# Layer 1's down bias as TensorE products in a two-layer conditioned block

**Profile.** One profiled execution on the slowest core, in us unless ns is written; L12 is line 12 of the kernel. 1 busy time (PEld: TensorE's weight loads), 2 busy tenths in 40 slices (PEclk: granted clock), 3 DMA queues, 4 the chain that ended last, 5 costly groups with the idle time before them and its releaser, 6 DMA issues.

```text
span 92.7 us, 1747 instructions
## 1 busy us (share of the span) xinstructions
PE 86.7 (94%) x584; PEld 75.9 (82%) x584; DVE 58.6 (63%) x161; ACT 63.4 (68%) x142; POOL 60.1 (65%) x74
## 2 busy tenths in 40 slices
PE   5999999989999999689999999999999999999960
PEld 3788795679889689469898998989989888999950
DVE  1489988593967973995895779630772505524660
ACT  2666888995997899918999997977387079500000
POOL 3056866487965899979989949999850294053100
PEclk9999999999999999999999999999999999999997
DMA  1999997249999900000000000030212020003422
GB/s 18 362 361 393 400 318 224 72 105 290 415 399 422 394 18 7 0 0 4 0 0 0 7 0 0 0 113 0 113 42 78 0 111 2 0 0 113 166 95 78
DMA packets 5565, 11.87 MB, mean 128 GB/s; under 512 B 742, under 2 KB 1446, under 8 KB 5558
## 3 DMA queue, kind: packets, MB, share of 16 engines
q1 hardware_dynamic: 5270, 11.50, 34.9%
q10 hardware_dynamic: 288, 0.28, 0.9%
HBM read 9.65 MB, written 2.13 MB: 127 GB/s over the span
## 4 chain that ended last, share of the span: by engine, by line
PE 57%; DMA 10%; DVE 9%; SPq 8%; POOL 6%; issue 6%; ACT 1%; POOLq 0%; ACTq 0%
DMA w_up<-in_ff_w_dram 10%; PE ps_down L747 8%; PE ps_up L714 8%; PE ps_down L748 8%; PE ps_down L749 8%; PE ps_up L710 7%; PE ps_up L709 7%; POOL xres L641 4%; PE ps_tr L697 3%; DVE norm_lo L428 3%; SPq L224 3%; SPq L220 2%; DVE stats L408 2%; DVE h_lo L436 1%; SPq L231 1%
## 5 line engine op out<-in xcount | busy, mean ns | idle before, releaser
L641 POOL TENSOR_TENSOR xres<-xres,branch 128x512 f32<-128x512 f32 x14 | 18.0, 1301 | 12.3 <-DVE branch L446 12.3
L747 PE MATMUL ps_down<-w_down_hi,h_hi 128*128 128x256 f32 x80 | 23.0, 288 | 0.4 <-DVE h_lo L436 0.4
L318 ACT ACTIVATE ps_up<-ps_up,up_bias 128x256 f32<-128x256 f32 x48 | 19.3, 464 | 5.6 <-PE ps_up L714 5.6
L436 DVE TENSOR_TENSOR h_lo<-ps_up,h_hi 128x512 fp32r<-128x512 f32 x24 | 15.5, 682 | 12.0 <-ACT h_hi L325 12.0
L748 PE MATMUL ps_down<-w_down_lo,h_hi 128*128 128x256 f32 x80 | 22.6, 283 | 0.0
L749 PE MATMUL ps_down<-w_down_hi,h_lo 128*128 128x256 f32 x80 | 22.6, 283 | 0.0
L634 POOL TENSOR_TENSOR xres<-xres,gate 128x512 f32<-128x512 f32 x16 | 20.4, 1301 | 0.2 <-DMA gate<-gate_scratch 0.2
L709 PE MATMUL ps_up<-norm_hi,w_up_lo 128*128 128x512 f32 x44 | 17.8, 404 | 0.0
L408 DVE BATCH_NORM_STATS2 stats<-xres 128x6 f32<-128x256 f32 x32 | 11.8, 416 | 9.3 <-POOL xres L641 6.5
L710 PE MATMUL ps_up<-norm_hi,w_up_hi 128*128 128x512 f32 x44 | 17.3, 392 | 0.0
L298 ACT ACTIVATE xhat<-xres,mean_rstd,rstd 128x256 f32<-128x256 f32 x28 | 14.8, 621 | 3.2 <-POOL mean_rstd L614 3.1
(11 more groups left out here) (74 smaller groups left out, 105.6 us busy)
## 6 DMA issues: line engine op xcount, KB each, us to landing
gate<-gate_scratch SPq DMA_DIRECT2D x8, 512.0 KB, 7.9
xres<-in_x_dram SPq DMA_DIRECT2D x8, 256.0 KB, 5.3
out_dram<-xres SPq DMA_DIRECT2D x6, 256.0 KB, 2.0
ada_sb<-in_ada_w_dram SPq DMA_DIRECT2D x5, 256.0 KB, 6.0
w_up<-in_ff_w_dram SPq DMA_DIRECT2D x1, 512.0 KB, 9.1
w_down<-in_ff_w_dram SPq DMA_DIRECT2D x1, 512.0 KB, 6.0
out_dram<-xres SPq DMA_DIRECT2D x4, 128.0 KB, 1.7
ada_sb<-in_ada_w_dram ACTq DMA_DIRECT2D x1, 256.0 KB, 4.1
```

The lines of the kernel that those rows point to most:

```text
L318: act.activation(area, area, (ACT.Gelu, ACT.Gelu_apprx_tanh)[n], bias=up_bias[n][:, m, b:b + 1]).then_inc(gelu_done, 1)
L436: dve.tensor_tensor(h_lo[:, i % 2, m, :], ps_up[bank(i, m)][:, :], h_hi[:, i % 2, m, :].bitcast(F32), ALU.subtract).then_inc(h_lo_ready, 1)
L641: pool.tensor_tensor(dst, dst, branch[:, i % 2, hb, :, :], ALU.add).then_inc(residual_done, 1)
L747: pe.matmul(dst, h_hi[:, i % 2, m, rows], w_down_hi[n][:, m, :], start=(m == 0), stop=False)
```

**Old kernel.**

| what | value |
|---|---|
| median of 3 runs | 96.97 us (95.36 to 97.26) |
| profiled execution, its own time | 94.87 us |
| its span in the profile | 92.7 us |
| TensorE products busy | 86.7 us (94%) |
| ScalarE busy | 63.4 us (68%) |
| GpSimd busy | 60.1 us (65%) |
| VectorE busy | 58.6 us (63%) |
| `add_bias` on GpSimd (L634) | 16 operations of 1301 ns |
| `add_branch` on GpSimd (L641) | 14 operations of 1301 ns |
| GpSimd's low part of layer 2's `w_up` (L619), 128x1024 | 2.39 us |
| gates spread from DRAM | 8 transfers of 512 KB |

**Task.**

```python
emb = dot(silu(t), ada_w) + ada_b
shift_msa, scale_msa, gate_msa, shift_mlp, scale_mlp, gate_mlp = split(emb, 6)
norm = ln(x) * (1.0 + scale_msa) + shift_msa
h = gelu(dot(norm, ssm_w1) + ssm_b1)              # hidden 256
x = x + gate_msa * (dot(h, ssm_w2) + ssm_b2)
norm2 = ln(x) * (1.0 + scale_mlp) + shift_mlp
hf = gelu_tanh(dot(norm2, ff_w1) + ff_b1)         # hidden 512
x = x + gate_mlp * (dot(hf, ff_w2) + ff_b2)
```

**Modification.** Layer 1's down bias is no longer added to `xres`. Before each down product of layer 1, TensorE sums the bias into the same accumulator: a weight of 1/8 times eight equal rows of `b2` high parts and eight of low parts. VectorE makes these parts. The rows come by small transfers into buffers that GpSimd zeroes. Layer 1's gates are spread without their bias rows, from a scratch of their own. VectorE's gate products and statistics, and GpSimd's low part of layer 2's `w_down`, change their places.

```diff
+            def load_row_bias():
+                sp.wait_ge(rows_zeroed, 3)
+                for j in range(SLOTS):
+                    sp.dma_start(row_bias[SLOT * j:SLOT * j + B, :], row_biases[j:j + 1].to_broadcast([B, D])
+                                 ).then_inc(row_bias_loaded, 16)
+
+            def load_down_biases():
+                sp.dma_start(down_bias[SLOT:SLOT + B, :], ff_b2.rearrange("(a f) -> a f", a=1).to_broadcast([B, D])
+                             ).then_inc(down_bias_loaded, 16)
+                for j in range(SLOTS):
+                    sp.dma_start(b2_rows[SLOT * j:SLOT * j + B, :], b2.rearrange("(a f) -> a f", a=1).to_broadcast([B, D])
+                                 ).then_inc(b2_loaded, 16)
...
-            load_rows(row_bias, row_biases, row_bias_loaded)
-            load_rows(down_bias, down_biases, down_bias_loaded)
+            load_row_bias()
             load_w(w_up[1], ff_w1, w_up_loaded[1])
             load_x(6)
             load_x(7)
-            store_gates(0)
-            store_gates(1)
+            load_down_biases()
+            sp.wait_ge(gates_ready, 1)
+            sp.dma_start(gate_scratch0, gate_rows[0:B, 0, :]).then_inc(gates_stored[0], 16)
             spread_gates(0)
             spread_gates(1)
+            sp.wait_ge(gated_bias_ready, 1)
+            sp.dma_start(gate_scratch1, gate_rows[SLOT:SLOT + B, :, :]).then_inc(gates_stored[1], 16)
             load_w(w_down[1], ff_w2, w_down_loaded[1])
             spread_gates(2)
             spread_gates(3)
...
+            act.wait_ge(eighths_set, 1)
+            act.activation(eighths_r[:, :], eighths[:, :], ACT.Identity).then_inc(eighths_ready, 1)
             split_weight(w_up_hi[0], w_up[0], w_up_loaded[0], w_up_hi_ready[0])
...
+            def parts_of_b2():
+                dve.wait_ge(b2_loaded, 16 * SLOTS)
+                dve.tensor_copy(b2_parts[:, :], b2_rows[:, :]).then_inc(b2_hi_ready, 1)
+                dve.wait_ge(b2_hi_ready, 1)
+                for low in (SLOT, 3 * SLOT):
+                    rows = slice(low, low + SLOT)
+                    dve.tensor_tensor(b2_parts[rows, :], b2_rows[rows, :], b2_parts[rows, :].bitcast(F32), ALU.subtract
+                                      ).then_inc(b2_parts_ready, 1)
...
             dve.tensor_copy(w_up_hi[1][:, :, :], w_up[1][:, :, :]).then_inc(w_up_hi_ready[1], 1)
+            parts_of_b2()
             split_h(0, 0)
             split_h(0, 1)
...
             rows_of_shift()
+            apply_gate(0, 0)
             split_norm(2, 0)
             split_norm(2, 1)
             up_bias_of(1)
+            apply_gate(0, 1)
             split_h(1, 0)
             split_h(1, 1)
-            apply_gate(0, 0)
-            apply_gate(0, 1)
 
             ln_stats(4, whole)
             split_norm(3, 0)
             split_norm(3, 1)
             apply_gate(1, 0)
+            apply_gate(1, 1)
             split_h(2, 0)
             split_h(2, 1)
-            apply_gate(1, 1)
-
-            ln_stats(5, whole)
+
             split_norm(4, 0)
             split_norm(4, 1)
             apply_gate(2, 0)
+            apply_gate(2, 1)
             split_h(3, 0)
             split_h(3, 1)
-            apply_gate(2, 1)
+            ln_stats(5, whole)
...
+            pool.memset(row_bias[:, :], 0.0).then_inc(rows_zeroed, 1)
+            pool.memset(down_bias[:, :], 0.0).then_inc(rows_zeroed, 1)
+            pool.memset(b2_rows[:, :], 0.0).then_inc(rows_zeroed, 1)
...
             ln_scales(3)
-            add_bias(0)
             add_branch(0, 0)
             add_branch(0, 1)
+            split_weight(w_down_lo[1], w_down[1], w_down_hi[1], w_down_hi_ready[1], w_down_lo_ready[1])
             ln_scales(4)
-            add_bias(1)
             add_branch(1, 0)
             add_branch(1, 1)
-            add_bias(2)
             ln_scales(5)
             add_branch(2, 0)
             add_branch(2, 1)
-            split_weight(w_down_lo[1], w_down[1], w_down_hi[1], w_down_hi_ready[1], w_down_lo_ready[1])
             ln_scales(6)
-            add_bias(3)
...
+            def down_bias_product(hb):
+                rows = slice(2 * SLOT * hb, 2 * SLOT * (hb + 1))
+                pe.matmul(ps_down[hb][:, :, :], eighths_r[rows, :],
+                          b2_parts[rows, :].rearrange("p (a f) -> p a f", a=1).to_broadcast([2 * SLOT, CT, D]),
+                          start=True, stop=False, tile_position=(2 * SLOT * hb, 0))
+
             def down(i, hb):
-                if i > 0:
+                if i == 0:
+                    down_bias_product(hb)
+                elif i < NG and hb == 0:
+                    pe.wait_ge(gated, half_count(i - 1, HALVES - 1))
+                    for half in range(HALVES):
+                        down_bias_product(half)
+                elif i >= NG:
                     pe.wait_ge(gated, half_count(i - 1, hb))
...
             pe.wait_ge(up_bias_ready, 1)
+            pe.wait_ge(b2_parts_ready, 2)
+            pe.wait_ge(eighths_ready, 1)
             down(0, 0)
```

More of the change, by code:

```diff
@@ L23, in conditioned_block_kernel @@
     w2: bass.AP,
-    down_biases: bass.AP,
+    b2: bass.AP,
+    ff_b2: bass.AP,
     ff_w1: bass.AP,
     ff_w2: bass.AP,
-    gate_scratch: bass.AP,
+    gate_scratch0: bass.AP,
+    gate_scratch1: bass.AP,
     out: bass.AP,
@@ L99, in conditioned_block_kernel @@
         down_bias = sb("down_bias", [2 * SLOT, D])
+        b2_rows = sb("b2_rows", [P, D])
+        b2_parts = sb("b2_parts", [P, D], F32R)
+        eighths = sb("eighths", [P, P])
+        eighths_r = sb("eighths_r", [P, P], F32R)
         gate_rows = sb("gate_rows", [P, 2, D])
         shift_rows = sb("shift_rows", [P, P])
-        gate = sb("gate", [P, 2 * B, 2, D])
+        gate0 = sb("gate0", [P, B, D])
+        gate1 = sb("gate1", [P, B, 2, D])
         table_probe = sb("table_probe", [P, 3])
@@ L152, in conditioned_block_kernel @@
         gated_bias_ready = sem("gated_bias_ready")
+        rows_zeroed = sem("rows_zeroed")
+        b2_loaded = sem("b2_loaded")
+        b2_hi_ready = sem("b2_hi_ready")
+        b2_parts_ready = sem("b2_parts_ready")
+        eighths_set = sem("eighths_set")
+        eighths_ready = sem("eighths_ready")
         stats_done = sem("stats_done")
@@ L213, in cols_of, with gate_of_half @@
             return slice(HT * hb, HT * (hb + 1))
+        def gate_of_half(i, hb):
+            b = HALVES * group_of(i) + hb
+            return gate0[:, b:b + 1, :] if i < NG else gate1[:, b, 0:1, :]
         block = ctx.enter_context(nc.Block())
@@ L228, in load_w @@
                 sp.dma_start(dst[:, :, :], w).then_inc(signal, 16)
[L230 to L236, removed]
-            def spread_gates(i):
[L239 to L244, removed]
+            def load_row_bias():
[3 more added lines that the diff above has]
+                                 ).then_inc(row_bias_loaded, 16)
@@ new lines, in load_down_biases @@
+            def load_down_biases():
[4 more added lines that the diff above has]
+                                 ).then_inc(b2_loaded, 16)
+            def spread_gates(i):
+                b = HALVES * group_of(i)
+                if i < NG:
+                    sp.wait_ge(gates_stored[0], 16)
+                    dst, src = gate0[:, b:b + HALVES, :], gate_scratch0[b:b + HALVES]
+                    dst, src = dst.rearrange("p b f -> p (b f)"), src.rearrange("(a b) f -> a (b f)", a=1)
+                else:
+                    sp.wait_ge(gates_stored[1], 16)
+                    dst, src = gate1[:, b:b + HALVES, :, :], gate_scratch1[b:b + HALVES]
+                    dst, src = dst.rearrange("p b w f -> p (b w f)"), src.rearrange("(a b) w f -> a (b w f)", a=1)
+                sp.dma_start(dst, src.to_broadcast([P, src.shape[1]])).then_inc(gates_loaded[i], 16)
@@ L444, in apply_gate @@
                     dve.wait_ge(gates_loaded[i], 16)
-                row = HALVES * i + hb
                 dve.tensor_tensor(branch[:, i % 2, hb, :, :], ps_down[hb][:, :, :],
-                                  gate[:, row, 0:1, :].to_broadcast([P, CT, D]), ALU.mult).then_inc(gated, 1)
+                                  gate_of_half(i, hb).to_broadcast([P, CT, D]), ALU.mult).then_inc(gated, 1)
             def bias_of(col, chunks):
@@ L484, in rows_of_modulations @@
             def rows_of_modulations():
-                dve.wait_ge(row_bias_loaded, 16)
+                dve.wait_ge(row_bias_loaded, 16 * SLOTS)
                 dve.wait_ge(rows_summed, 1)
                 dve.tensor_tensor(gate_rows[:, 0, :], ps_rows, row_bias[:, :], ALU.add).then_inc(gates_ready, 1)
+            def parts_of_b2():
[6 more added lines that the diff above has]
+                                      ).then_inc(b2_parts_ready, 1)
             def rows_of_shift():
@@ L496, in _ @@
             dve.memset(cond_silu[:, :, :], 0.0).then_inc(cond_zeroed, 1)
+            dve.memset(eighths[:, :], 1.0 / B).then_inc(eighths_set, 1)
             ln_stats(0, first_half)
```

(34 more changed lines are left out.)

**Predicted.** With TensorE gapless from about 41 us, the time was set by when layer 2's first up product gets through, plus TensorE's added work. Terms -1.2 - 0.6 - 0.3 + 0.8 + 0.9 = -0.4 us; forecast 96.5 us, range 94.7 to 98.0.

**Outcome.** Change in run time: +6.8%.

| | before | after |
|---|---|---|
| median of 4 runs, us | 96.66 (95.36 to 97.26) | 102.03 (101.66 to 104.0) |
| ratio after to before, 95% interval | | 1.068 [1.063, 1.074] |
| profiled execution, its own time and span, us | 94.87, 92.7 | 101.96, 99.9 |
| GpSimd busy, us | 60.1 | 51.2 |
| TensorE products busy, us | 86.7 | 91.6 |

The kernel became 6.8% slower. GpSimd has 9 us less to do, as meant, and the time still grew: by 6.5 us by the ratio.

A forecast was written before the change was run, and what follows sets the result against it.

The forecast's parts named there:

- Three short operations and their handshakes cost about 0.8 us: VectorE making the b2 parts between the cast of w_up and h_lo, on the first down product's chain: +0.8 us.
- The wait for norm_lo goes: gain 1.2 us: Layer 2's start: TensorE no longer stands for norm_lo of run 4, as VectorE's run 5 statistics move behind it: -1.2 us.
- the stretch that the prediction called gapless: TensorE from about 41 us to the end of the last down product, claimed to have no gap.
- Those scales at 32 to 33 us, as before: Scales of run 4, now behind GpSimd's low part of w_down (about 2.4 us): expected at 32 to 33 us, unchanged.
- Eight products of 0.23 us are 1.8 us, of which 0.9 us show: TensorE's added bias products, each priced like an up product: 1.8 us in all, +0.9 us of it showing.
- w_up lands perhaps 0.3 us sooner: w_up's landing at 17.4 us comes perhaps 0.3 us sooner, as the bias rows shrink from 192 KB to 72 KB.
- The strongest way to the other side: b2 rows, issued last, land about 1.5 us after w_up; VectorE holds up h_lo and everything behind it: 98.3 us.

The follow-up runs named there:

- run 5: Not a follow-up run: a numbered part of the kernel's own work, in layer 2; its up products began at 48.27 us before, 55.31 us in the changed kernel.
- run 4: Not a follow-up run: a numbered part of the kernel's own work, in layer 2; its first up product began at 37.52 us before, 43.40 us in the changed kernel.
- run 7: Not a follow-up run: a numbered part of the kernel's own work; its transposes began at 66.01 us before, 73.16 us in the changed kernel.

**Why the prediction was wrong.**

The forecast was 96.5 us, no real change; the kernel took 102.03 us, 6.8% more. The main cause is one VectorE instruction in the wrong company: the cast that makes the high parts of b2. It was put between the cast of `w_up` and h_lo of run 0, on the chain to the first down product, and it ran while GpSimd worked on two SBUF-to-SBUF operations in a row. It took 3.15 us where it takes 0.29 us alone. With nothing else changed but GpSimd's low part of `w_up` held back until the parts of b2 were made, the ratio to before fell from 1.068 to 1.027 [1.021, 1.033], 4.0 of 6.5 us.

- "Three short operations and their handshakes cost about 0.8 us." This is the step that failed. The place on the chain was right; the price came from the duration of a wider cast with GpSimd idle. From the start of the b2 cast to h_lo it was 4.1 us (17.40 to 21.48 us). With GpSimd idle in that time it was 1.2 us (17.31 to 18.54 us), so even alone the three operations cost 0.4 us more than the forecast had. What a VectorE cast costs depends on what GpSimd does at that time, and the trace of before, with GpSimd's 2.39 us operation at 18.22 us, right behind the cast of `w_up`, had what was needed to ask. By the Trainium skill, "SBUF — State Buffer", section "Who interferes with whom", a VectorE cast in a mode that takes two ports and a GpSimd instruction exclude each other for a whole instruction. The trace agrees: the cast ended 0.16 us after GpSimd's operation both at 20.39 and at 18.06 us.
- The wait cost more than its length. TensorE stood for 2.76 us and came back at the granted clock 0.50, so the first twelve products of the down step were 0.21 us apart instead of 0.12: about 1.1 us more. The prediction did not have this term. With GpSimd held back the pause was 0.45 us and the clock stayed at 1.00 from 18 to 26 us.
- "The wait for norm_lo goes: gain 1.2 us." It went: TensorE's lateness against before shrank from about 5.9 to 4.4 us at that point. But the same move that was to pay for it, run 5's statistics behind norm_lo and behind h_lo of run 3, made xhat of run 5 late: its statistics ended at 47.2 us instead of 38.2, and TensorE waited in layer 2, in the stretch that the prediction called gapless. With the statistics back in their old place, beside GpSimd held back, the ratio fell from 1.027 to 1.007 [1.003, 1.011], 1.9 us, and norm_lo was still not late. So the move was not needed for the gain. Nor is it shown that the bias adds taken off GpSimd gave all of it: norm_lo was ready at 38.8 us there, 1.0 us sooner than before, and TensorE, later by the parts and the products, asked for it at 40.4 us, 1.8 us later than before. The prediction looked at whom the statistics held up, and not at who needs them.
- "Those scales at 32 to 33 us, as before." In the changed kernel the scales of run 4 were made from 35.2 to 37.1 us, behind the late first down product; with GpSimd held back and the statistics in their old place from 31.3 to 33.2 us, against 30.2 to 32.1 us before. That reading held, once the cast was out of the way.
- "Eight products of 0.23 us are 1.8 us, of which 0.9 us show." By the trace one product alone takes 0.42 us to the next product's start (26.78 to 27.20 us) and a pair 0.43 us (31.69 to 32.12 us), so the eight take 2.1 us. Left out, with GpSimd held back and the statistics in their old place, they gave 1.3 us (1.007 to 0.994), with about 0.6 us of uncertainty, and 1.6 us by the traces from 12 us on. The term of 0.9 us was too small by 0.4 to 0.7 us.
- "w_up lands perhaps 0.3 us sooner." It was issued at 8.70 us and took 5.5 us instead of 9.1, so it landed at about 14.2 us, over 3 us sooner. Little came of it: its cast still had to follow the gate rows on VectorE and started at 16.80 us, 0.65 us sooner than before (16.26 us where the clock in the head was whole).
- The strongest way to the other side named the right place, h_lo held up by the b2 parts, with another cause: rows that land late. No DMA moved anything from 18 to 20 us, so the rows were there. Its price, 98.3 us, lacked both the clock and the late statistics.

The three parts that were tested give 4.0 + 1.9 + 1.3 = 7.2 us, while the change lost 6.5 us (6.8% of 95.5); without them the kernel is at 0.994 [0.989, 0.999], about 0.6 us faster than before. The traces give the same account from the transposes at 12.4 to 12.9 us to those of run 7: 53.6 us before and 60.3 us after, of which GpSimd's order is 3.4, the place of the statistics 2.1 and the products 1.6 us, and 53.2 us is left. The gain that is left would be that of the smaller transfers and of GpSimd's relief, less the parts of b2 on VectorE; no run takes these apart.

Not settled: the profile of the changed kernel also has the granted clock at 0.50 from 8 to 10 us and 0.65 from 10 to 12 us, and some 0.5 us of lateness from it (the transposes at 12.88 instead of 12.39 us). It is there with GpSimd held back too (0.52 and 0.63), and not in the profile with both GpSimd held back and the statistics in their old place, whose kernel has the same head; so it isn't laid to the change. What brings it on stays open.

**What to carry to other kernels.**

Before a copy or cast from SBUF to SBUF is put on VectorE's critical chain, look at what GpSimd runs in that time: a 0.3 us cast became a 3.15 us one, and ordering the GpSimd operation behind it gave most of the loss back (GpSimd was still done 0.7 us before its next work could start). When an instruction is moved behind others to free a chain, follow its own output too: the statistics that nobody seemed to need were the start of the next run. And a pause of TensorE is priced with the slower clock that may follow it, here 2.8 us and another 1.1 us for the products behind it.

**What the runs showed of the hardware.**

- The waiting cast did not get in between two GpSimd instructions. It was issued at 17.40 us while the first ran (to 18.08 us), and the second, which started at 18.04 us, went ahead of it for its whole 2.35 us. With a semaphore wait between the two, the cast ran in the gap and took 0.81 us. With GpSimd idle it took 0.29 us.
- It works both ways: GpSimd's 64x256 product took 1.05 us when it began inside VectorE's cast of `w_up`, and 0.73 us before the change and where it began after VectorE's casts.
- Not every VectorE operation is held up: h_lo, which reads PSUM and SBUF, took 1.28 us for two beside GpSimd's 2.39 us operation before the change, and 1.29 us with GpSimd idle.
- Two bias products on the two halves of the array's rows took 0.43 us together, one alone 0.42 us. The Trainium skill, "TensorEngine Tiling (Array Packing)", section "Key Properties", says that different tiles can run in parallel; the trace agrees, the second product of a pair cost 0.01 us. It says in the same place that a change of the tiling mode drains the engine; a product of 512 columns took 0.23 us in the up step, and the 0.2 us more of a lone bias product with the next product's start would fit that, but no run here took the mode change alone.
